# Last differential attention: the order of TensorE's work inside a step

## The diff under test

The call of `pv` for the step before stands directly behind the step's last `pass2`, ahead of the values, the work for the batch before and after, and the transposes of the maxima. It stood behind all of them. Nothing else is changed, and the other engines' programs are the same.

```diff
                         pass2(b, g, st, 3, turn)
+                        if st > 0:
+                            pv(b, g, st - 1)
+                        elif g > 0:
+                            pv(b, g - 1, TT - 1)
+                        elif before is not None:
+                            pv(before, NG - 1, TT - 1)
                         if (g, st) == V_AT:
                             values(b)
                         if before is not None:
 ...
                                 turn_max(b, g + 1)
                             elif after is not None:
                                 turn_max(after, 0)
-                        if st > 0:
-                            pv(b, g, st - 1)
-                        elif g > 0:
-                            pv(b, g - 1, TT - 1)
-                        elif before is not None:
-                            pv(before, NG - 1, TT - 1)
```

## The computation

```python
q = rope((x @ Wq).reshape(b, s, 2 * H, hd)).transpose(0, 2, 1, 3) * scaling
k = rope((x @ Wk).reshape(b, s, 2 * H, hd)).transpose(0, 2, 1, 3)
v = (x @ Wv).reshape(b, s, H, 2 * hd).transpose(0, 2, 1, 3)
probs = softmax(einsum('bhqd,bhkd->bhqk', q, k)).reshape(b, H, 2, s, s)
w = probs[:, :, 0] - lam * probs[:, :, 1]
attn = einsum('bhqk,bhkd->bhqd', w, v)
attn = attn * rsqrt(mean(attn * attn) + EPS) * subln_g * (1 - LAMBDA_INIT)
return attn.reshape(b, s, H * 2 * hd) @ Wo
```

## The kernel as it stood

| | |
|---|---|
| median of 3 runs | 4503.06 us (4500.5 to 4503.2) |
| profiled execution | 4501.69 us, span 4499.8 us |
| span: PE, DVE, ACT, POOL busy | 86%, 69%, 61%, 36% |
| 3200 to 3300 us, inside this attention: PE, DVE, ACT, POOL busy | 83.16, 81.88, 71.59, 17.93 us of 100 |
| granted TensorE clock in that stretch | 0.98 of full speed |

### One profiled run, no edit

The page is one execution under the profiler, slowest core; times in us unless marked ns, Lnnn a source line. Parts: engine busy times, 40 slices in busy tenths (PEclk is TensorE's granted clock), DMA queues, the critical chain, the costliest instruction groups (busy, mean ns, idle before and its releaser), DMA issues. The chain is left out here.

```text
span 4499.8 us, 70056 instructions
## 1 busy us (share of the span) xinstructions
PE 3850.7 (86%) x24474; PEld 1542.7 (34%) x24474; DVE 3105.2 (69%) x4838; ACT 2739.0 (61%) x4401; POOL 1609.5 (36%) x1140
## 2 busy tenths in 40 slices
PE   5677878776999999997999988888888789999997
PEld 0122222224434434443444432222221244444443
DVE  6899999995666655554655668877887266666664
ACT  7999999994345553225222237666777466666664
POOL 7999999993223310000100012111110033333331
PEclk9999999997989998998999989999998699999999
DMA  1221333333133203322333211111100132222221
GB/s 68 38 46 39 58 60 60 60 58 62 65 69 57 50 15 118 100 69 78 113 103 103 96 40 32 31 29 27 27 24 1 59 76 69 69 71 67 71 71 38
DMA packets 225119, 268.86 MB, mean 60 GB/s; under 512 B 94952, under 2 KB 134248, under 8 KB 223984
## 3 DMA queue, kind: packets, MB, share of 16 engines
q1 hardware_dynamic: 224752, 264.11, 24.2%
HBM read 164.63 MB, written 36.45 MB: 45 GB/s over the span
## 5 line engine op out<-in xcount | busy, mean ns | idle before, releaser
L1772 POOL TENSOR_TENSOR a_dmg<-a_d_pad 128x1856 f32<-128x1856 f32 (+3 forms) x256 | 1002.6, 3968 | 36.9 <-PE PS L1879 21.7
L1452 ACT ACTIVATE a_probs<-PS 128x512 f32<-128x512 f32 x1024 | 538.2, 605 | 277.4 <-PE PS L1290 277.2
L1501 DVE TENSOR_REDUCE a_mx<-PS 128x2 f32<-128x1024 f32 x512 | 603.0, 1220 | 110.2 <-PE PS L1277 101.9
L2081 DVE SCALAR_TENSOR_TENSOR a_bond<-a_a_pad,a_pos,PS 128x512 f32<-128x512 f32 (+3 forms) x1024 | 665.8, 717 | 0.3 <-PE PS L1879 0.3
L593 ACT ACTIVATE m_silu<-PS 128x512 f32<-128x512 f32 x344 | 205.3, 597 | 630.7 <-PE PS L521 627.5
L1961 ACT ACTIVATE a_dmg<-a_dmg,w_a 128x1856 f32<-128x1856 f32 (+3 forms) x256 | 489.8, 1913 | 3.7 <-POOL a_dmg L1772 3.7
L1953 ACT ACTIVATE a_bond<-a_bond 128x1856 f32<-128x1856 f32 (+3 forms) x256 | 466.9, 1824 | 26.7 <-DVE a_bond L2081 25.5
L686 DVE TENSOR_TENSOR m_prod<-m_silu,PS 128x512 f32<-128x512 f32 x344 | 236.3, 687 | 298.1 <-PE PS L525 284.3
L1879 PE MATMUL PS<-a_dmg,w_a 128*32 128x480 f32 (+3 forms) x2048 | 277.6, 615 | 134.1 <-ACT a_dmg L1961 133.5
L1879 PE MATMUL PS<-a_bond,w_a 128*32 128x480 f32 (+3 forms) x2048 | 283.4, 627 | 126.0 <-ACT a_bond L1953 113.0
L521 PE MATMUL PS<-X,w_m 128*128 128x512 f32 x688 | 355.2, 598 | 1.4 <-ACT m_silu L593 1.4
(11 more groups left out here) (308 smaller groups left out, 6346.4 us busy)
## 6 DMA issues: line engine op xcount, KB each, us to landing
f_swap<-f_crossed SPq DMA_DIRECT2D x512, 64.0 KB, 2.0
m_spread<-scratch SPq DMA_DIRECT2D x152, 192.0 KB, 2.7
m_spread<-scratch SPq DMA_DIRECT2D x208, 128.0 KB, 2.9
scratch<-a_probs SPq DMA_DIRECT2D x64, 256.0 KB, 10.5
f_v_even<-f_v SPq DMA_DIRECT2D x128, 128.0 KB, 2.3
strip_scratch<-a_parts SPq DMA_DIRECT2D x96, 128.0 KB, 2.3
m_spread<-scratch SPq DMA_DIRECT2D x48, 256.0 KB, 3.3
m_spread<-scratch SPq DMA_DIRECT2D x144, 64.0 KB, 2.7
```

The costliest lines, as they stand in the source:

```text
L1452: act.activation(probs[:, step % RING, j, :], PS[:, 4 + v % 3, :], ACT.Exp)\
L1501: dve.tensor_reduce(mx[:, g % 2, tt, 2 * pr:2 * pr + 2], PS[:, bank:bank + 2, :], AX, ALU.max, negate=True).then_inc(maxed.sem, 1)
L1772: return pool.tensor_tensor(dmg[:, n % RING, :, t0:], later, own, ALU.subtract)
L2081: m = dve.scalar_tensor_tensor(bond[:, n % RING, c, t0:], a_pad[:, g, d + t0:d + T], pos[:, d:d + 1], PS[:, OWN + g, t0:], ALU.add, ALU.su ...
```

## Forecast, written ahead of the run

In the last differential attention, TensorE and VectorE were taken as nearly balanced, waiting in turns. About 18 us at the transposes plus 12 us at other waits made 30 us less than 4503.06: 4473 us, range 4452 to 4493.

## Measured

Faster: a run takes 1.3% less time than it did.

The changed kernel takes 4440.82 us (three runs, 4436.86 to 4446.93), against 4503.06 us: a ratio of 0.9869, interval 0.9849 to 0.989. That is 62 us faster, twice the 30 us that were forecast and outside the range.

A forecast was written before the change was run, and what follows sets the result against it.

The forecast's parts named there:

- The step with transposes: Last differential attention: products with the values fill 0.28 of TensorE's 0.39 us wait at the transposes; about 18 us over 64 groups.
- The other waits: TensorE's waits for a maximum at sums, values and projections (5.6, 5.6, 4.9 us): three quarters of 16 us gained, 12 us.
- The sum of the order: Whole kernel: 18 us at the transposes and 12 us at the other waits, in sum 30 us less.
- the forecast's strongest doubt: Transposes over 0.7 us later hold up VectorE and their bank, net 0.2 us per group: 4516 us; slower had chance 0.04.

## Review

### Why the prediction had the way right and the size wrong

**The main cause.** (The attention works 8 batches, each in 8 groups of four steps.) The change took 62 us off because the products with the values, which need nothing from VectorE, fill the time in which TensorE stood waiting for VectorE to free a bank. That pays twice. By the two traces the attention became 52 us shorter. About 32 us of these are the filled waits themselves, read from steps that ran at the full clock in both orders. The other 20 us go with TensorE's clock, which was at 1.2 GHz for 49 us less of this attention, 39 us of them in the last batch. The size fits: a step of that batch took 3.69 us at the lower level and 2.39 us at the full clock, and at that rate 49 us of the lower level cost 17 us (an estimate). The remaining 9 us lie outside the attention, in code that did not change; they are of the size by which executions of one kernel differ (33 further ones of the kernel before ran from 4485 to 4515 us). The split is good to a few microseconds.

**The step with transposes: right.** The forecast was that TensorE's 0.39 us wait at the transposes of the maxima, once a group, is filled but for what ScalarE's copy of the finished group holds back, 0.28 us gained in each of 64 steps, 18 us. The trace shows exactly that chain (0.19 us of waiting for the copy, then products, then transposes without a wait) and 0.20 us gained in batches 2 to 5, 0.35 us in the others, some 15 us in all.

**The other waits: right in kind, too small in size.** Three quarters of 16 us were forecast for the waits at the sums, the values and the projections, other work of TensorE that uses the same banks: 12 us. At the full clock the steps with the values, the sums and the first projection became 0.94, 0.42 and 0.91 us shorter, those with the mean squares and the output projection, which the sum had left out, 0.54 us each; the first step of the second group gave 0.56 us back, where TensorE now waits for VectorE's rotation. With the products moved in all steps but those with transposes, a batch at the full clock took 2.3 us less.

**The sum of the order: right, in part by luck.** A batch at the full clock (the medians of its 32 steps added up) went from 101.97 to 97.77 us. Six of these are 25 us, and the first and last batch add some 2 and 5 us by the same differences: 32 us, where 30 were forecast. The two terms missed in opposite directions: 15 us for 18 at the transposes, and so 17 us for 12 at the other waits.

**What failed: the clock had no term.** The prediction took all durations as fixed, as they stand in a stretch with the clock at 0.98, and put the clock's part at nothing without a reason. It has no step for what a shorter wait does to the clock, nor for the last batch, where the mean was 0.80. Two runs show that the clock is a cause and no mere accompaniment. With the new order in the last batch alone, the kernel took 0.41% less (18 us), of which the order by itself gives 5; the batch ran at 1.00 and took 89.3 us in place of 107.6. With the old order and extra matmuls that nobody reads in the last two groups, the kernel became 0.13% faster (6 us) by doing more: four of these steps took 9.8 us at a clock of 1.00, where two traces of the kernel before show 14.8 us at 0.50 and 13.1 us at 0.64. And 20 executions of the unchanged kernel go the same way: from 4512.75 us at a mean granted clock of 0.942 to 4488.17 us at 0.950, which is 3 us for each 0.001 (a straight line through all 20 gives 2.5). The change lifted the mean from 0.946 (those 20) to 0.953: 18 to 21 us by these rates, an estimate.

The Trainium skill tells of something of this kind: the page TensorE: Matmul & The Clock Gate, in its section "A second HAM failure mode: psum-queue depth-cycling", has a kernel that cycles through PSUM banks and whose TensorE is idle for short moments between groups of matmuls, so often that its clock swings between the two levels. The trace agrees in part: before, TensorE waited at banks for 0.4 to 1.1 us at a time, at a clock of 0.80 in the last batch; with these waits filled it was 0.98. But some of the low stretches lie in the last two groups, where four steps at a clock of 0.50 waited for ScalarE alone.

**Was it the order, or the filled wait?** With the products just as early, but behind the same wait, the kernel took 4515.82 us, 0.47% more than before: the order by itself gains nothing. That the forecast's strongest doubt, later transposes holding up VectorE, named almost the same time (4516 us) is chance. In that run the steps with transposes took 3.25 us, no longer than before, and the time was lost in two other steps of a batch and at a lower clock. In the changed kernel the doubt did not come true either: VectorE waits 0.25 us for the transposes and 0.38 us before a later pair of maxima, and no longer has the 0.57 us wait that stood right behind the transposes.

**Where the clock was won.** With the products moved ahead of the transposes alone, the kernel took 0.67% less and the last batch was at 0.98; with them moved in all other steps it took 0.28% less and the last batch was at 0.89. So in these traces, one of each kernel, the waits at the transposes carry most of the clock's part. Why the clock falls in the last batch, more than in the six ahead of it, isn't settled. That batch has no following one, and in its last two groups no maxima to prepare, so TensorE has less to do there; but the changed kernel ran four of these very steps at 1.00. Low stretches of before also lie in its second to fourth group, where the work is the usual, and which waits decide there no run here separates.

### What to carry to other kernels

When two engines take turns at waiting for each other, look for work of the waiting engine that does not need what it waits for, and put it where the wait is; check that what it delays had slack on the other engine, as here the 0.57 us that VectorE waited. Before summing such a gain on TensorE, read the granted clock of every stretch of the stage, the last iteration of the loop with it: where it stands well below 1, as here at 0.80, filled waits can give back more than their own length (17 us of the last batch, 5 of them by the order). And compare steps at the same clock before calling a shorter step a gain of the order.

### What was new about the hardware

In one batch TensorE, busy for 88 of 108 us and with waits of 0.4 to 1.1 us at its banks in between, ran at a mean granted clock of 0.80; the same 540 matmuls with those waits filled ran at 1.00 and took 89.3 us. Extra matmuls that nobody reads, in the last two groups of that batch, made the kernel 6 us faster. And the mean granted clock of one unchanged kernel differed from execution to execution between 0.942 and 0.950 and its time with it, by 0.6%, so that single traces of two kernels may be compared by step only where both had the full clock.
